# In-place work in PSUM on the state term and the output, and a decay scan that reads its identity from PSUM, in a fused two-layer kernel

**Profiler page.** The page is one execution under the profiler, slowest core; times in us unless marked ns, Lnnn a source line. Parts: engine busy times, 40 slices in busy tenths (PEclk is TensorE's granted clock), DMA queues, the critical chain, the costliest instruction groups (busy, mean ns, idle before and its releaser), DMA issues. The chain is left out here.

```text
span 2832.0 us, 42142 instructions
## 1 busy us (share of the span) xinstructions
PE 2573.0 (91%) x12424; PEld 2047.4 (72%) x12424; DVE 2073.1 (73%) x2639; ACT 1420.4 (50%) x2411; POOL 1633.3 (58%) x1311
## 2 busy tenths in 40 slices
PE   6479999999999999999999999999977999999997
PEld 5257777777777777777777777777765888877775
DVE  5468888989889898888989888898972353453423
ACT  2236665666665666666566666666662221231211
POOL 1148787787878788787787878778770000150000
PEclk9889999999999999999999999999998999999999
DMA  5444433333443345454334444433325313232311
GB/s 182 129 92 74 78 73 87 64 83 74 66 80 74 83 74 144 92 67 81 75 82 72 72 74 67 84 75 83 60 51 155 106 61 105 92 93 97 87 45 53
DMA packets 276144, 239.55 MB, mean 85 GB/s; under 512 B 24592, under 2 KB 215184, under 8 KB 275872
## 3 DMA queue, kind: packets, MB, share of 16 engines
q1 hardware_dynamic: 274352, 232.97, 37.6%
q0 software_dynamic: 1712, 5.56, 0.6%
HBM read 196.67 MB, written 41.81 MB: 84 GB/s over the span
## 5 line engine op out<-in xcount | busy, mean ns | idle before, releaser
L653 POOL TENSOR_TENSOR m_q_acc<-m_q_acc,m_q_mask 128x576 f32<-128x576 f32 x448 | 685.7, 1531 | 322.0 <-ACT m_q_mask L906 272.7
L60 PE MATMUL m_p_in<-m_xn,m_wx 128*128 128x512 f32 x2304 | 565.2, 397 | 49.1 <-DVE m_cv L705 25.3
L60 PEld LDWEIGHTS m_p_in<-m_xn,m_wx 128*128 128x128 f32 x2304 | 428.5, 189 | 145.2 <-DVE m_cv L705 28.6
L705 DVE SCALAR_TENSOR_TENSOR m_cv<-m_p_in,m_cp,m_cv 128x511 f32<-128x511 f32 (+2 forms) x576 | 425.1, 742 | 46.2 <-ACT m_cv L868 32.7
L60 PE MATMUL m_p_ou<-m_ow,m_yt 128*128 128x512 f32 x1536 | 409.9, 418 | 9.6 <-DVE m_yt L733 6.2
L60 PE MATMUL m_p_gate<-m_wg,m_xn 128*128 128x512 f32 x1536 | 377.5, 395 | 6.1 <-ACT m_sg L880 6.1
L901 ACT ACTIVATE m_q_mask<-m_q_w 128x576 f32<-128x576 f32 x448 | 302.5, 675 | 135.2 <-POOL m_q_acc L653 75.0
L60 PEld LDWEIGHTS m_p_ou<-m_ow,m_yt 128*128 128x128 f32 x1536 | 294.5, 199 | 75.7 <-issue 7.6
L714 DVE TENSOR_TENSOR_SCAN m_dec<-m_dab,m_eye 128x1024 f32<-128x1024 f32 x128 | 339.2, 2650 | 0.0
L60 PEld LDWEIGHTS m_p_gate<-m_wg,m_xn 128*128 128x128 f32 x1536 | 286.2, 189 | 69.1 <-ACT m_sg L880 10.3
L906 ACT ACTIVATE m_q_mask<-m_q_mask 128x576 f32<-128x576 f32 x448 | 307.1, 685 | 14.2
(11 more groups left out here) (193 smaller groups left out, 3875.5 us busy)
## 6 DMA issues: line engine op xcount, KB each, us to landing
m_dab<-dat SPq DMA_DIRECT2D x128, 512.0 KB, 14.6
m_raw<-in_wx_dram SPq DMA_DIRECT2D x90, 256.0 KB, 5.3
m_raw<-in_ow_dram SPq DMA_DIRECT2D x64, 256.5 KB, 8.1
t_xn<-xnt SPq DMA_DIRECT2D x32, 512.0 KB, 6.6
m_raw<-in_wg_dram SPq DMA_DIRECT2D x62, 256.0 KB, 3.5
m_q_w<-in_w_dram SPq DMA_DIRECT2D x32, 288.0 KB, 6.4
dq<-m_q_res SPq DMA_DIRECT2D x32, 288.0 KB, 5.9
xnt<-n_xh SPq DMA_DIRECT2D x16, 512.0 KB, 2.9
```

The costliest lines, as they stand in the source:

```text
L60: last = pe.matmul(out, stat(a, k), mov(b, k), start=(n == 0), stop=(n == 3 * kt - 1))
L653: pool.tensor_tensor(q_acc[:], q_acc[:], q_mask[:, j % 2, :, :], ALU.subtract).then_inc(q_add, 1)
L705: dve.scalar_tensor_tensor(out=cv[:, b, j, d:SEQ], in0=p_in[j % 2][:, 0:SEQ - d], scalar=cp[:, j, 3 - d:4 - d], in1=cv[:, b, j, d:SEQ], op ...
```

**Old kernel.**

| what | value |
|---|---|
| time, median of 3 runs | 2829.88 us (2826.45 to 2833.8) |
| the profiled execution's own time, and its span | 2834.62 us, 2832.0 us |
| TensorE busy over the span | 2573.0 us (91%) |
| VectorE busy | 2073.1 us (73%) |
| GpSimd busy | 1633.3 us (58%) |
| ScalarE busy | 1420.4 us (50%) |
| 400 to 1000 us of the span (state-space phase): TensorE, VectorE, GpSimd, ScalarE busy | 565.10, 528.78, 476.76, 378.03 us of 600 |
| 2300 to 2832 us (tail phase): TensorE, VectorE busy | 507.27, 227.01 us of 532 |

**Computes.**

```python
def step(state, inp):
    dA_t, dtx_t, B_t, C_t = inp
    state = state * dA_t[..., None, None] + dtx_t[..., None] * B_t[:, :, None, :]
    y_t = jnp.einsum('bhpn,bhn->bhp', state, C_t)
    return (state, y_t)
...
y = jnp.moveaxis(ys, 0, 1) + x * D[None, None, :, None]
y = y.reshape(B, L, I)
yg = y.reshape(B, L, G, GROUP_SIZE)
var = jnp.mean(yg * yg, axis=-1, keepdims=True)
yn = (yg * lax.rsqrt(var + EPS)).reshape(B, L, I) * norm_weight
yn = yn * jax.nn.silu(gate)
out = jnp.einsum('bli,di->bld', yn, out_proj_w)
```

**Modification.** The decay term of the carried state is multiplied in place in `p_ye` instead of into a buffer in SBUF (`t1`), and the sum of state and decay matrix stays in `p_yi` instead of going to `y` in SBUF; ScalarE's squares and VectorE's last product read it there. TensorE now waits for that last product (`yn_done`) before it writes `p_yi` again, where it waited for the sum (`y_done`). The scan of 8 heads, whose second operand was an identity repeated 8 times in SBUF, becomes four scans of two heads, whose second operand is an identity written twice into the right half of the bank `p_bg`, once, at the start of the phase. TensorE's writes to the left half of `p_bg` in `turn_in` now wait for the scan of the same slot (`scan_done`).

```diff
...
-        eye8 = sb("eye8", [P, HPG, P])
+        ident = sb("ident", [P, P])
         xs, dtx, xw, xd = (sb(n, [P, 2, 512]) for n in ("xs", "dtx", "xw", "xd"))
         bt = sb("bt", [P, 2, P])
         state = sb("state", [P, 512])
-        t1 = sb("t1", [P, 512])
-        y = sb("y", [P, 2, 512])
+        yn = sb("yn", [P, 2, 512])
...
+        eye2 = p_bg[:, 2 * P:4 * P]
...
-                dve.tensor_tensor_scan(out=dec[:, r, :], data0=dab[:, r, :], data1=eye8[:].rearrange("p h t -> p (h t)"),
-                                       initial=0.0, op0=ALU.mult, op1=ALU.add).then_inc(scan_done, 1)
+                for h in range(0, HPG * P, 2 * P):
+                    last = dve.tensor_tensor_scan(out=dec[:, r, h:h + 2 * P], data0=dab[:, r, h:h + 2 * P], data1=eye2,
+                                                  initial=0.0, op0=ALU.mult, op1=ALU.add)
+                last.then_inc(scan_done, 1)
...
+                dve.tensor_copy(eye2.rearrange("p (h t) -> p h t", h=2),
+                                ident[:].rearrange("p (o t) -> p o t", o=1).to_broadcast([P, 2, P])).then_inc(eye_ok, 1)
+                dve.wait_ge(eye_ok, 1)
...
-                    dve.tensor_tensor(heads(t1[:]), heads(p_ye[:]), bc(par[:, b, c, EXC_, :], HD), ALU.mult).then_inc(t1_done, 1)
+                    dve.tensor_tensor(heads(p_ye[:]), heads(p_ye[:]), bc(par[:, b, c, EXC_, :], HD), ALU.mult).then_inc(t1_done, 1)
                     dve.wait_ge(t1_done, 3 * q + c + 1)
                     dve.wait_ge(xd_done, u + 2)
-                    dve.tensor_tensor(xd[:, r, :], xd[:, r, :], t1[:], ALU.add).then_inc(xt_done, 1)
+                    dve.tensor_tensor(xd[:, r, :], p_ye[:], xd[:, r, :], ALU.add).then_inc(xt_done, 1)
                     dve.wait_ge(xt_done, 3 * q + c + 1)
                 else:
                     dve.wait_ge(xd_done, u + 2)
                 dve.wait_ge(b_done, u + 2)
                 dve.wait_ge(c_done, (u if kind == "first" else u - 1) + 1)
-                dve.tensor_tensor(y[:, r, :], p_yi[:], xd[:, r, :], ALU.add).then_inc(y_done, 1)
+                dve.tensor_tensor(p_yi[:], p_yi[:], xd[:, r, :], ALU.add).then_inc(y_done, 1)
...
-                dve.scalar_tensor_tensor(out=y[:, r, :], in0=y[:, r, :], scalar=rs[:, r:r + 1], in1=sg[:, s % 4, :],
+                dve.scalar_tensor_tensor(out=yn[:, r, :], in0=p_yi[:], scalar=rs[:, r:r + 1], in1=sg[:, s % 4, :],
                                          op0=ALU.mult, op1=ALU.mult).then_inc(yn_done, 1)
...
-                act.activation(junk[:], y[:, r, :], ACT.Square, accum_out=ss[:, r:r + 1]).then_inc(sq_done, 1)
+                act.activation(junk[:], p_yi[:], ACT.Square, accum_out=ss[:, r:r + 1]).then_inc(sq_done, 1)
...
-            def turn_in(u, q, s, turned):
+            def turn_in(u, q, s, turned, scanned):
...
                 pe.wait_ge(m_done, u + 1)
                 pe.wait_ge(bt_done, u + 1)
-                pe.transpose(p_bg[:, 0:P], cv[:, b, 4, ch], ident)
+                pe.wait_ge(scan_done, scanned + 1)
+                pe.transpose(p_bg[:, 0:P], cv[:, b, 4, ch], ident[:])
                 pe.matmul(p_bg[:, P:2 * P], cv[:, b, 4, ch], cv[:, b, 5, ch], start=True, stop=True).then_inc(a_done, 1)
...
-                    last = pe.transpose(p_turn[:, k * P:(k + 1) * P], y[:, s % 2, k * P:(k + 1) * P], ident)
+                    last = pe.transpose(p_turn[:, k * P:(k + 1) * P], yn[:, s % 2, k * P:(k + 1) * P], ident[:])
...
-                    pe.wait_ge(t1_done, 3 * q + c)
+                    pe.wait_ge(xt_done, 3 * q + c)
...
-                pe.wait_ge(y_done, u + 1)
+                pe.wait_ge(yn_done, u + 1)
...
-                    turn_in(u + 1, hf * HQ + g * GQ + (s + 1) // 4, (s + 1) % SLOTS, u)
+                    turn_in(u + 1, hf * HQ + g * GQ + (s + 1) // 4, (s + 1) % SLOTS, u, u + 2 if kind == "last" and s >= SLOTS - 2 else u + 3)
...
```

More of the change, by code:

```diff
@@ L424, in ssm_phase @@
         q_max, q_safe, q_inv = (sb(n, [P, QB]) for n in ("q_max", "q_safe", "q_inv"))
-        ident = eye8[:, 0, :]
         p_in = [ps("p_in0"), ps("p_in1")]
         p_gate, p_turn, p_bg, p_yi, p_ye, p_ou = (ps(n) for n in ("p_gate", "p_turn", "p_bg", "p_yi", "p_ye", "p_ou"))
-        eye_ld, cp_ld = sem("eye_ld"), sem("cp_ld")
+        eye_ld, eye_ok, cp_ld = sem("eye_ld"), sem("eye_ok"), sem("cp_ld")
         xn_ld = [sem(f"xn_ld{i}") for i in range(2)]
@@ L567, in prologue @@
                 sp.dma_start(cp[:], cp_dram[0]).then_inc(cp_ld, 16)
-                sp.dma_start(eye8[:], S.eye8_dram).then_inc(eye_ld, 16)
+                sp.dma_start(ident[:], S.ident_dram).then_inc(eye_ld, 16)
                 sp.dma_start(sacc[:, XBC:FIRST, :], wg_dram[0, :, 0:FIRST - XBC, :]).then_inc(first_ld[2], 16)
@@ L1004, in turn_in @@
                 for k in range(4):
-                    pe.transpose(p_turn[:, k * P:(k + 1) * P], cv[:, b, k, ch], ident)
+                    pe.transpose(p_turn[:, k * P:(k + 1) * P], cv[:, b, k, ch], ident[:])
                 pe.wait_ge(m_done, u + 1)
                 pe.wait_ge(bt_done, u + 1)
-                pe.transpose(p_bg[:, 0:P], cv[:, b, 4, ch], ident)
+                pe.wait_ge(scan_done, scanned + 1)
+                pe.transpose(p_bg[:, 0:P], cv[:, b, 4, ch], ident[:])
                 pe.matmul(p_bg[:, P:2 * P], cv[:, b, 4, ch], cv[:, b, 5, ch], start=True, stop=True).then_inc(a_done, 1)
@@ L1029, in prologue @@
                 pe.wait_ge(eye_ld, 16)
-                turn_in(0, 0, 0, 0)
+                turn_in(0, 0, 0, 0, 2)
                 for w in range(1, GATES_AHEAD):
@@ L1769, in program @@
         S = Scope(nc, ctx)
-        S.ident_dram, S.masks_dram, S.eye8_dram = ins["ident"], ins["masks"], ins["eye8"]
+        S.ident_dram, S.masks_dram = ins["ident"], ins["masks"]
         S.desc_dram, S.rep_dram = ins["desc"], ins["rep"]
@@ L1829 @@
     a["ident"] = eye
-    a["eye8"] = np.repeat(eye[:, None, :], HPG, 1)
     a["masks"] = np.stack([eye, (i[:, None] <= i[None]).astype(np.float32), (i[:, None] > i[None]).astype(np.float32),
```

**Predicted.** TensorE and VectorE were taken to bound the state-space phase together. VectorE's saving of 132 us against TensorE waits of 80 and 42 us gave -10 us: 2820 us, range 2760 to 2890 us.

**Outcome.** New time over old: 1.068, so slower.

| | before | after |
|---|---|---|
| time, median | 2831.84 us (4 runs) | 3023.97 us (4 runs, 3020.59 to 3026.27) |
| ratio, 95% interval | | 1.068 (1.0664 to 1.0695): 6.8% slower |
| the profiled execution's span | 2832.0 us | 3023.8 us |
| 400 to 2000 us: TensorE, VectorE, GpSimd busy | 1501.79, 1409.90, 1273.92 us of 1600 | 1390.78, 1186.60, 947.36 us of 1600 |
| granted TensorE clock in that stretch | 0.99 | 0.94 |

The tail phase kept its length (from the start of VectorE's last scan to the end 740 us before and 742 us after), so all of the loss lies in the state-space phase. All three busiest engines are less busy there than before: they wait more, and not for one another's work alone.

A forecast was written before the change was run, and what follows sets the result against it.

The forecast's parts named there:

- 2.4 us for the four: VectorE's scan: four shorter scans guessed at 2.4 us where the one scan takes 2657 ns, saving another 32 us.
- The wait of the turn-in for the scan: TensorE's turn-in write must follow the slot's scan: 1.25 us lost in 64 of 128 slots, 80 us.
- slots with two pieces arrive late enough: TensorE's turn-in: slots with two pieces before it lose nothing to the scan wait; only 64 of 128 slots pay.
- Shorter instructions with one input in PSUM: VectorE's last product and carried sum: about 0.38 us saved in 128 slots, 0.53 us in 96; 49 and 51 us.
- I let all of it reach the path: State-space phase: VectorE's whole 132 us saving shortens the kernel, since TensorE's turn-in often waits for VectorE's low part.
- TensorE's wait for the last product: Matmuls into the output bank wait about 0.69 us more in some 61 of 128 slots: 42 us lost.
- the 100 us: VectorE's saving from one PSUM input each for last product and carried sum, forecast at 49 and 51 us.
- the 32 us of the sum: VectorE's saving from replacing the 2657 ns scan by four shorter ones guessed at 2.4 us.
- The strongest way to the other side: TensorE already sets the pace in most slots: half of 132 us arrives, both waits paid; +56 us, about 2886 us.

**Why the prediction was wrong.**

The forecast was 2820 us (2760 to 2890); measured were 3023.97 us against 2831.84. Main cause, shown: the three additional scan instructions in each slot lengthened VectorE's loop from 269 to 293 instructions, and where the loop then lay in the program VectorE stood at each of the 12 returns to its start, while instructions were fetched again (97 packets on the instruction queue, 36 before). It stood 143.1 us there, up to 14.1 us at a time. With nothing changed but 60 tiny memsets ahead, which move the loop, the kernel took 2900.95 us, with 38 packets and no such wait: 123 of the 192 us were the loop's place. Those 2900.95 us still lie outside the range: the rest is a new wait of TensorE for the scan, which cost 140 us when it was added by itself to the kernel with the work in place, and so more than ate up what the shorter instructions gave.

1. **What the new instructions cost.** The forecast counted the four scans by their duration alone (2.4 us for the four). That held: 666 ns each, 2.42 us from first to last in the slot read. That they are also code was not counted at all, and this missing term cost 123 us, 64% of the loss. Cutting the old kernel's scan into four, from SBUF, with the loop as long and at the same place as in the changed kernel, brought the same 12 gaps (146.5 us) and the same 97 packets on the instruction queue, where the kernel before has 36, with neither work in PSUM nor a new wait.

   The page "Runtime: NRT & Kernel Launch" of the Trainium skill says under "Instruction fetch mechanics" that most engines hold two blocks of 16 KiB, 256 instructions each, and that a taken branch to a block that isn't held forces a fetch before the engine goes on. The traces agree: a loop of 293 instructions stood at its returns in one place, with some 5 packets of instructions for each, and didn't in another, 60 instructions on. No run here shows the size of a block.

2. **The wait of the turn-in for the scan** (TensorE turns the inputs of the next slot, one of 128 rounds of the phase, into the bank that the scan now reads) was the right mechanism, mis-sized: forecast 80 us, 1.25 us in the 64 slots with one piece of 12 matmuls ahead of the turn-in, since "slots with two pieces arrive late enough". Put alone into the kernel with the work in place, this wait cost 140 us: 75 of about 99 slots waited from 400 to 2000 us, 153.2 us in all, and 64 us of these stood in slots with two pieces. The forecast read one slot, the last of its eight. The trace before already had the rest. In slot 1, which has two pieces, the write (L1008) began at 930.48 us and the scan (L714) ended at 934.58 us, 4.1 us later, since VectorE turns to two products of the output weights (L775) first:

```profile
929.73 1.40 DVE L775 SCALAR_TENSOR_TENSOR m_ow<-m_raw,m_ow 128x512 fp32r<-128x512 f32 x2
...
930.48 0.27 PE L1008 MATMUL m_p_bg<-m_eye,m_cv 128*128 128x128 f32 x1
...
931.05 3.53 DVE L714 TENSOR_TENSOR_SCAN m_dec<-m_dab,m_eye 128x1024 f32<-128x1024 f32 x1
```

3. **Shorter instructions with one input in PSUM** came as forecast: the last product from 1070 to 746 ns, the carried sum from 1225 to 692 ns, none of the short scans over 689 ns. What failed is the step "I let all of it reach the path". The work in place by itself gave 22.7 us (2811.54 us), where the sum had it at 100 us less 42 us for TensorE's wait for the last product. That wait came out near its term, 28.9 us in about 106 of 128 slots, so the term that failed is the 100 us: by an estimate from these two numbers (35 us of wait in 128 slots, and 22.7 us gained) some 58 us of it reached the end time. The four scans from PSUM were worth 51 us once TensorE waited for their end, more than the 32 us of the sum.

4. **The strongest way to the other side** (TensorE sets the pace, only half of the gain arrives) pointed the right way and gave 2886 us, near the 2901 us of the whole change with its loop moved. That nearness is in part luck, as it took the wait for the scan at 80 us instead of 140. It couldn't give 3024 us, since the loop's code wasn't in it.

What stays open: where exactly a loop of this length begins to cost. The loop of 293 instructions was tried in two places, and the old length in one, 10 instructions ahead of where the changed kernel's loop starts; so what the length and what the start contribute wasn't separated, nor how far the 269 instructions are from the same fate. And why a return costs 9 to 14 us isn't shown either.

**What to carry to other kernels.**

An instruction added to a hardware loop can have a price that its duration doesn't show: when one engine stands at the first instruction behind the loop's return, its input long there and no releaser in the profile, compare the packets of the instruction queues, then move the loop by some tens of idle instructions before judging the change itself. Whoever moves an operand into a bank that another engine writes each round buys a wait for every reader of that bank: count in how many slots the writer comes before the reader is done, over a whole round and not in one slot. And a VectorE instruction with two inputs in SBUF, beside a busy GpSimd, cost more cut than whole here (four scans 4.4 us, one 2.66 us), so try such a cut only once one input is elsewhere.

**What the runs showed of the hardware.**

A return to VectorE's loop at which instructions were fetched again cost 9 to 14 us of VectorE's time, and some 10 us of it (123 us by 12) reached the end time. TensorE's granted clock fell behind the gap. The stretches around one gap of the changed kernel (us; busy us and counts by engine; granted clock; DMA share; GB/s):

```profile
1003.00:1006.00 3.00, 3.00 (x16) 2.52 (x15) 0.00 (x0) 1.60 (x3) 2.60 (x3) 1.00 0.27 58
1006.00:1015.00 9.00, 2.92 (x13) 2.07 (x12) 3.07 (x5) 0.94 (x3) 0.09 (x1) 0.92 0.17 37
1015.00:1024.00 9.00, 6.17 (x18) 4.86 (x19) 8.39 (x13) 5.43 (x10) 7.53 (x7) 0.51 0.26 80
1024.00:1040.00 16.00, 16.00 (x82) 12.91 (x81) 12.34 (x19) 9.08 (x16) 10.29 (x10) 1.00 0.26 63
```

TensorE was busy 2.92 of 9 us, and after that its granted clock was 0.51, about the 1.2 GHz level, for 9 us: the 12 matmuls of the projection took 5.00 us there, and 3.03 us one slot later.

What a cut of the scan costs was the other surprise: the same 1024 columns of scan took 2657 ns in one instruction and 4 x 1108 ns in four, both from SBUF. The page "SBUF — State Buffer" of the Trainium skill says under "Who interferes with whom" that a VectorE instruction with two inputs in SBUF contends with a GpSimd instruction that reads SBUF, over a port pair that is an exclusive lock, and that one with at most one input in SBUF, outside some faster modes, doesn't. The traces agree: from SBUF a short scan took 639 ns at best and 1921 ns at worst, and all 248 of 512 that took over 800 ns overlap work of GpSimd; with one input in PSUM all 512 took 634 to 689 ns.
